# A graph attention layer: scaling the rows of x and the last addition on GpSimd, the shift added by TensorE

## What was changed

For graphs 2 to 7, GpSimd multiplies the rows of x by the inverse roots into xn, in place of the eight activations of ScalarE that also added the shift; TensorE transposes xn as a product with the identity and adds a second product, the broadcast shift column with the identity, into the same PSUM region. GpSimd instead of VectorE adds the two branches in num, for all graphs but the last. The variances of the second norm of a graph and of the first norm of the graph three after it are brought together, so that one set of inverse roots serves both, later in the order of heads; division and statistics on VectorE move from head 1 to head 2, and the statistics of x from head 2 to head 3. The next load of x waits for the scaling in place of the activations. The diff without the declarations:

```diff
@@ -267,6 +268,12 @@
 
         block = ctx.enter_context(nc.Block())
 
+        def out_shift(n):
+
+            if isinstance(n, int) and n >= Bn - 3:
+                return p_shift, n - (Bn - 3) + 1
+            return ln_shift, n + 4
+
         def settle(eng):
 
             eng.sem_inc(waits_met, 1)
@@ -311,8 +318,11 @@
                     sp.dma_start(s1bc[:, 2 * q:2 * q + 2, :],
                                  s1_rows[p:p + 1, 2 * q:2 * q + 2, :].broadcast_to([P, 2, N])).then_inc(s1bc_ld[q], 16)
 
-            def load_x_ln(n, left=None):
-                sp.wait_ge(ln_done, n if left is None else left)
+            def load_x_ln(n):
+                if isinstance(n, int) and n == 2:
+                    sp.wait_ge(ln_done, 1)
+                else:
+                    sp.wait_ge(xr_done, n - 2)
                 sp.dma_start(tiles(x_ln[:, :, :]), nodes(graph(x, n))).then_inc(x_ln_ld, 16)
 
             def store_out(n):
@@ -328,7 +338,7 @@
 
             scores_out(0, 0)
             sp.wait_ge(ln_rest, T - R)
-            load_x_ln(2, 1)
+            load_x_ln(2)
             for t_, v in ((gam, gamma), (bet, beta)):
                 sp.dma_start(t_[:, :], v.rearrange("(a d) -> a d", a=1).broadcast_to([P, F])).then_inc(affine_ld, 16)
 
@@ -357,7 +367,7 @@
         @block.gpsimd
         def _(pool):
             pool.memset(ident[:, :], 0.0).then_inc(ident_zero, 1)
-            pool.memset(minus_half[:, :], -0.5).then_inc(consts, 1)
+            pool.memset(minus_half[:, :, :], -0.5).then_inc(consts, 1)
             pool.wait_ge(ident_zero, 1)
             pool.affine_select(out=ident[:, :], in_=ident[:, :], compare_op=ALU.not_equal, fill=1.0, base=0,
                                pattern=[[-1, P]], channel_multiplier=1).then_inc(consts, 1)
@@ -372,12 +382,12 @@
             def load_adj(n):
                 pool.dma_start(tiles(adj8[:, :, :]), nodes(graph(adj, n))).then_inc(adj_ld, 16)
 
-            def inverse_roots(n, half, roots, negated, done):
-                pool.tensor_tensor(rs[:, half, :], var[:, half, :], minus_half[:, :], ALU.pow).then_inc(roots, 1)
+            def inverse_roots(n, halves, roots, negated, done):
+                pool.tensor_tensor(rs[:, halves, :], var[:, halves, :], minus_half[:, halves, :], ALU.pow).then_inc(roots, 1)
                 pool.wait_ge(roots, n + 1)
-                pool.tensor_scalar(nrs[:, half, :], rs[:, half, :], -1.0, None, ALU.mult).then_inc(negated, 1)
+                pool.tensor_scalar(nrs[:, halves, :], rs[:, halves, :], -1.0, None, ALU.mult).then_inc(negated, 1)
                 pool.wait_ge(negated, n + 1)
-                pool.tensor_tensor(shift[:, half, :], mv[:, half, :, 0], nrs[:, half, :], ALU.mult).then_inc(done, 1)
+                pool.tensor_tensor(shift[:, halves, :], mv[:, halves, :, 0], nrs[:, halves, :], ALU.mult).then_inc(done, 1)
 
             def gen(b, p, h):
 
@@ -397,12 +407,29 @@
             pool.wait_ge(consts, CONSTS)
             for n in range(2):
                 pool.wait_ge(ln_var, n + 1)
-                inverse_roots(n, n, ln_roots, ln_neg, ln_shift)
+                inverse_roots(n, slice(n, n + 1), ln_roots, ln_neg, ln_shift)
             gen(0, 0, 0)
             gen(0, 0, 1)
 
+            def scale_rows(n):
+
+                pool.wait_ge(ln_roots, n + 1)
+                pool.tensor_tensor(xn[:, :, :], x_ln[:, :, :],
+                                   rs[:, 0, :].rearrange("p (t a) -> p t a", a=1).broadcast_to([P, T, F]),
+                                   ALU.mult).then_inc(xr_done, 1)
+
+            def add_up(n, p):
+
+                pool.wait_ge(p_rho, n + 1)
+                pool.wait_ge(p_sub, n + 1)
+                pool.tensor_tensor(num[:, :, :].rearrange("p (t h) c -> p t (h c)", t=T),
+                                   num[:, :, :].rearrange("p (t h) c -> p t (h c)", t=T), summ[p][:, :, :],
+                                   ALU.add).then_inc(p_add, 1)
+
             def batch(b, p, front, post, ahead):
                 for h in range(H):
+                    if h == 2 and post:
+                        add_up(b - 1, 1 - p)
                     if h < H - 2:
                         gen(b, p, h + 2)
                     elif front:
@@ -413,17 +440,19 @@
                     if h == (2 if post else 5) and ahead:
                         pool.wait_ge(mask_ps, (b + 2) * K)
                         load_adj(b + 2)
-                    if h == 2 and post:
-                        pool.wait_ge(p_var, b)
-                        inverse_roots(b - 1, 1, p_roots, p_neg, p_shift)
-                    if h == 3 and ahead:
+                    if h == 3 and not ahead:
+                        pool.wait_ge(p_var, b - (Bn - 3))
+                        inverse_roots(b - (Bn - 2), slice(1, 2), p_roots, p_neg, p_shift)
+                    if h == 4 and ahead:
                         pool.wait_ge(ln_var, b + 3)
-                        inverse_roots(b + 2, 0, ln_roots, ln_neg, ln_shift)
+                        pool.wait_ge(hT_ps, b + 2)
+                        inverse_roots(b + 2, slice(0, 2 if post else 1), ln_roots, ln_neg, ln_shift)
+                        scale_rows(b + 2)
 
             for b in range(Bn):
                 batch(b, b % 2, b < Bn - 1, b > 0, b < Bn - 2)
-            pool.wait_ge(p_var, Bn)
-            inverse_roots(Bn - 1, 1, p_roots, p_neg, p_shift)
+            pool.wait_ge(p_var, 3)
+            inverse_roots(2, slice(1, 2), p_roots, p_neg, p_shift)
 
 
         @block.tensor
@@ -454,7 +483,11 @@
                 last.then_inc(mask_ps, 1)
 
             def h_transpose(n):
-                pe.wait_ge(ln_done, n + 1)
+                scaled = not (isinstance(n, int) and n < 2)
+                if scaled:
+                    pe.wait_ge(xr_done, n - 1)
+                else:
+                    pe.wait_ge(ln_done, n + 1)
                 if not is_zero(n):
                     pe.wait_ge(values_done, n * 2)
                 if not (isinstance(n, int) and n < 3):
@@ -463,7 +496,12 @@
                 for t in range(T):
                     if is_zero(n) and t == R:
                         pe.wait_ge(ln_rest, T - R)
-                    last = nc.tensor.transpose(fps[:, t * P:(t + 1) * P], xn[:, t, :], ident[:, :])
+                    if scaled:
+                        nc.tensor.matmul(fps[:, t * P:(t + 1) * P], xn[:, t, :], ident[:, :], start=True, stop=False)
+                        last = nc.tensor.matmul(fps[:, t * P:(t + 1) * P], shift[:, 0, t:t + 1].broadcast_to([P, P]),
+                                                ident[:, :], start=False, stop=True)
+                    else:
+                        last = nc.tensor.transpose(fps[:, t * P:(t + 1) * P], xn[:, t, :], ident[:, :])
                 last.then_inc(hT_ps, 1)
 
             def scores_on_all(h):
@@ -652,7 +690,7 @@
                 last.then_inc(ln_done, 1)
 
             def unit_out(n, dst, t0=0, t1=T, front=False):
-                act.wait_ge(p_shift, n + 1)
+                act.wait_ge(*out_shift(n))
                 settle(act)
                 act.wait_ge(values_done, (n + 3) * 2 if front else Bn * 2)
                 settle(act)
@@ -692,10 +730,8 @@
                     if post and h == (6 if front else 4):
                         step = lambda: unit_out(b - 1, z_ps, front=front)
                         at = 2
-                    if front and not post and h == 6:
-                        step = lambda: unit_in(b + 2)
                     if front and post and h == 5:
-                        step = lambda: (exps(b + 1, 1 - p), unit_in(b + 2) if ahead else None)
+                        step = lambda: exps(b + 1, 1 - p)
                         at = 2
                     if post and h == (7 if front else 6):
                         step = lambda: out_exp(b - 1)
@@ -766,7 +802,7 @@
                                            mterm_bank(q)[:, c, :], ALU.mult, ALU.add).then_inc(summ_done, 1)
 
 
-            def ln_in(n, source=x_ln, half=0):
+            def ln_in(n, source=x_ln, half=0, both=False):
                 if half:
                     dve.wait_ge(x_second_ld, 16)
                 else:
@@ -781,7 +817,10 @@
                 for t in range(T):
                     v.bn_aggr(mv[:, half, t, :], stats[:, t, :]).then_inc(ln_mv, 1)
                 dve.wait_ge(ln_mv, (n + 1) * T)
-                v.tensor_scalar(var[:, half, :], mv[:, half, :, 1], EPS, None, ALU.add).then_inc(ln_var, 1)
+                halves = slice(0, 2) if both else slice(half, half + 1)
+                if both:
+                    dve.wait_ge(p_mv, (n - 2) * T)
+                v.tensor_scalar(var[:, halves, :], mv[:, halves, :, 1], EPS, None, ALU.add).then_inc(ln_var, 1)
 
             def unit_in_rest():
 
@@ -796,7 +835,7 @@
                                 ALU.mult).then_inc(mask_done, 1)
 
             def unit_out(n, t0, t1):
-                dve.wait_ge(p_shift, n + 1)
+                dve.wait_ge(*out_shift(n))
```

(25 more changed lines are left out.)

## The program it belongs to

```python
h = jnp.maximum(_layernorm(x, axis=-1), 0.0)
Wh = (h @ W).reshape(Bx, Nx, H, HEAD_DIM)
s1 = jnp.einsum('bnhd,d->bnh', Wh, a1)
s2 = jnp.einsum('bnhd,d->bnh', Wh, a2)
e = s1[:, :, None, :] + s2[:, None, :, :] + edge_emb[edge_types]   # edge_types is adj
e = jnp.where(e > 0, e, 0.2 * e)
e = jnp.where((adj == 0)[..., None], jnp.float32(-1000000000.0), e)
alpha = jax.nn.softmax(e, axis=2)
h = jnp.einsum('bijh,bjhd->bihd', alpha, Wh).reshape(Bx, Nx, OUT_F)
hn = (h - mu) * jax.lax.rsqrt(var + LN_EPS) * ln_gamma + ln_beta   # mu, var of h over the features
return x + jax.nn.elu(hn)
```

## The kernel as it stood

| what | value |
| --- | --- |
| time before, median of 3 runs | 506.64 us (505.23 to 508.66) |
| the profiled execution: time, span | 506.28 us, 504.5 us |
| busy share of the span: VectorE, ScalarE, GpSimd, TensorE | 88%, 88%, 78%, 81% |
| GpSimd's power for the inverse roots (line 376), 16 times | 39.9 us busy, 2497 ns each |
| idle before it, waiting for VectorE's two variances | 50.2 us |
| GpSimd's share of g (line 392), 164 times | 331.3 us busy, 2020 ns each |
| ScalarE's share of g (line 616), 340 times | 358.7 us busy, 1146 ns each |
| VectorE's masking of g (line 746), 64 times | 151.2 us busy, 30.2 us idle before it |

### Its profile

One profiled execution on the slowest core, in us unless ns is written; L12 is line 12 of the kernel. 1 busy time (PEld: TensorE's weight loads), 2 busy tenths in 40 slices (PEclk: granted clock), 3 DMA queues, 4 the chain that ended last, 5 costly groups with the idle time before them and its releaser, 6 DMA issues.

```text
span 504.5 us, 15749 instructions
## 1 busy us (share of the span) xinstructions
PE 409.5 (81%) x6586; PEld 400.3 (79%) x6586; DVE 443.8 (88%) x701; ACT 442.4 (88%) x539; POOL 393.2 (78%) x234
## 2 busy tenths in 40 slices
PE   6928989699968998589867999679967999798730
PEld 6728989699958988588866999579967999698730
DVE  4386889998899989999799997999799998997895
ACT  2499699999999998999989999999989999999402
POOL 3189999999997698578987599669997699989601
PEclk9878989979987899799999799879998799899965
DMA  7581769337702753157512873147412062110021
GB/s 135 99 329 14 76 253 157 96 31 137 299 23 68 84 251 128 55 71 149 214 64 86 84 256 126 43 68 123 199 79 84 4 250 89 44 43 1 3 84 42
DMA packets 14899, 56.00 MB, mean 111 GB/s; under 512 B 1648, under 2 KB 2544, under 8 KB 10736
## 3 DMA queue, kind: packets, MB, share of 16 engines
q1 hardware_dynamic: 12656, 46.62, 24.5%
q0 software_dynamic: 2176, 8.39, 16.9%
HBM read 75.71 MB, written 4.46 MB: 159 GB/s over the span
## 4 chain that ended last, share of the span: by engine, by line
DVE 37%; ACT 20%; issue 18%; PE 13%; POOL 9%; DMA 1%; DVEq 1%; ACTq 0%; POOLq 0%
ACT g L616 16%; DVE g L746 10%; POOL g L392 7%; DVE sumg L750 6%; PE acc L517 5%; PE mps L538 4%; DVE xp L855 3%; ACT xn L650 3%; POOL rs L376 2%; PE fps L482 2%; DVE stats L899 2%; DVE agg L892 2%; DVE fps L922 2%; DVE stats L775 2%; DVE num L874 1%
## 5 line engine op out<-in xcount | busy, mean ns | idle before, releaser
L392 POOL TENSOR_SCALAR g<-s1bc,bigs 128x1024 uint8<-128x1024 f32 x164 | 331.3, 2020 | 45.3 <-PE acc L517 20.1
L616 ACT ACTIVATE g<-s1bc,bigs 128x1024 fp8e4<-128x1024 f32 x340 | 358.7, 1146 | 0.0
L517 PE MATMUL acc<-xp,g 128*128 128x102 bf16 x4096 | 218.9, 216 | 29.1 <-DVE g L746 11.0
L517 PEld LDWEIGHTS acc<-xp,g 128*128 128x128 fp8e4 x4096 | 212.7, 101 | 33.1 <-issue 32.2
L746 DVE TENSOR_TENSOR g<-g,mask 128x2048 uint32<-128x2048 uint32 x64 | 151.2, 2363 | 30.2 <-POOL g L392 17.7
L538 PE MATMUL mps<-xp,mask 128*128 128x136 bf16 x1536 | 118.6, 237 | 1.0 <-ACT mask L632 1.0
L538 PEld LDWEIGHTS mps<-xp,mask 128*128 128x128 fp8e4 x1536 | 113.4, 99 | 1.1 <-issue 1.1
L376 POOL TENSOR_TENSOR rs<-var,minus_half 128x8 f32<-128x8 f32 x16 | 39.9, 2497 | 50.2 <-DVE var L912 39.2
L750 DVE TENSOR_REDUCE sumg<-acc 128x272 f32<-128x816 f32 x64 | 63.9, 998 | 0.2
L452 PE MATMUL mps<-pack,adj 128*128 128x32 bf16 x512 | 15.5, 178 | 17.2 <-ACT mask L632 13.4
L452 PEld LDWEIGHTS mps<-pack,adj 128*128 128x128 fp8e4 x512 | 14.5, 98 | 18.7 <-issue 18.7
(11 more groups left out here) (75 smaller groups left out, 302.5 us busy)
## 6 DMA issues: line engine op xcount, KB each, us to landing
s1bc<-s_rows SPq DMA_DIRECT2D x32, 1024.0 KB, 6.6
adj<-in_adj_dram POOLq DMA_DIRECT2D x8, 1024.0 KB, 13.9
x_res<-in_x_dram SPq DMA_DIRECT2D x9, 512.0 KB, 4.0
x_ln<-in_x_dram SPq DMA_DIRECT2D x7, 512.0 KB, 6.5
out_dram<-x_res SPq DMA_DIRECT2D x7, 512.0 KB, 2.8
out_dram<-x_res SPq DMA_DIRECT2D x2, 256.0 KB, 2.0
s_rows<-sT SPq DMA_DIRECT2D x8, 32.0 KB, 3.2
w_sb<-in_L_gnn_W_dram SPq DMA_DIRECT2D x1, 64.0 KB, 3.8
```

The lines of the kernel that those rows point to most:

```text
L392: pool.tensor_scalar(gu8[:, h % NG, j, :], s1bc[:, h, :], BIG, bigs2[p][:, j, h:h + 1], ALU.mult, ALU.add).then_inc(gen_pool, 1)
L517: last = nc.tensor.matmul(acc[h % 2][:, t, 0:CP].rearrange("p (a c) -> p a c", a=PARTS), g8[:, h % NG, j, t * P:(t + 1) * P], xp16[p][:, j ...
L616: nc.scalar.activation(g8[:, h % NG, j, :], s1, ACT.Relu, bias=bigs2[p][:, j, h:h + 1], scale=BIG, saturate=False).then_inc(gen_act, 1)
```

## A guess before measuring

It took ScalarE (55.79 us of a 58 us graph) as the pace, VectorE (53.91) close behind. Saving 2 to 3 us over four or five steady graphs, 8 to 15 us, gave 495 us, range 484 to 508.

## Measured

Change in run time: +1.6%.

The kernel after takes 515.37 us (median of 4 runs, 511.59 to 517.07), the kernel before beside it 507.53 us (505.23 to 508.66). The ratio is 1.0161, with a 95% interval of 1.012 to 1.0202: slower, by about 1.6%. The profiled execution took 517.07 us, with a span of 514.8 us against 504.5 us.

What follows compares the result with a forecast made beforehand.

Steps and rivals of the forecast that it cites:

- with the gaps that VectorE keeps the graph takes 55 to 56 us: Steady graphs: with ScalarE falling to about 52.6 us and VectorE to 51.9, a graph was to take this instead of 58.
- The size of the gain: Steady stretch: 2 to 3 us saved per graph over four or five graphs, 8 to 15 us in all.
- VectorE's term: VectorE in each steady graph: loses the addition, 2.02 us, and falls from 53.91 to 51.9 us busy.
- TensorE's added products: TensorE in each graph: eight more products, about 1.94 us like the eight transpositions, beside a wait it has anyway.
- GpSimd's two operations: Scaling and addition on GpSimd, 1024 and 1088 columns: 2 to 4 us each, leaving it at 46 to 50 us.
- The roots: GpSimd in each graph: loses one of two sets of inverse roots, 2.5 us for the power, and two small steps.
- The strongest way to slower: GpSimd's added work takes 5 us or more or slows VectorE: masking waits, about 518 us; slower by over 1% had 0.15.
- The start: First graphs: less is won there, since GpSimd is already busy for 57.09 of 60 us.

## Review

### Why the prediction was wrong

The main cause: the change moved VectorE's division and the outcome's statistics (4.9 us) from ahead of the masking of head 3 to behind it, into the stretch that ends with the affine, which ScalarE's exponential waits for. The statistics of x lay in that stretch already, and moved one head on. With that order alone, and the roots on GpSimd one head later as it requires, the old kernel took 516.5 us in place of 507.3, as much as the whole change (515.4). With only the 2.4 us of statistics of x taken out of that stretch, to ahead of that masking, the changed kernel took 501.8 us. The scaling alone made the old kernel 1.4 us slower (508.7). The addition on GpSimd and the shared roots were not run by themselves; if the parts add up, they give back about 3 us.

- What bounds the kernel. The prediction took ScalarE's 55.79 us and VectorE's 53.91 us of a 58 us graph as the pace. In the kernel before the two already waited for each other (ScalarE 1.3 us at its exponential of the outcome, VectorE 2.5 us at head 7), and the step from there failed: "with the gaps that VectorE keeps the graph takes 55 to 56 us" sums the busy times of each engine and leaves the order of the work as it was. The diff changed the order as well. In the changed kernel no engine is busy for more than 53.8 us of 58.7, and the graph is a ring of two stretches on two engines: 20.7 us of ScalarE, from its exponential to the g of head 3, and 38.1 us of VectorE, from there to the affine. Before, they were 24.8 and 33.9 us, and the sum was 58.7 as well: a graph in the middle gained nothing. The 4.9 us moved made the second stretch 4.75 us longer with the order alone, and time taken off ScalarE elsewhere comes back as its waits for VectorE (5.4 us a graph).
- The size of the gain, 2 to 3 us a graph, was within reach, but by an order that the prediction did not consider: with the statistics of x ahead of the masking of head 3, a graph takes 55.96 us in place of 58.66. With the scaling alone and the old order it took 57.57.
- VectorE's term was mis-sized. The addition taken off it was 2.02 us, but from one exponential to the next it was busy for 54.56 us before and 53.49 after, 1.07 less: one step before the addition (summ) took 2.12 us in place of 1.28 in the graphs in the middle.
- TensorE's added products were sized at 1.94 us, beside a wait that it has anyway. The doubled transposition took 3.8 to 6.7 us in place of 1.05 to 1.94 (3.8 at a granted clock of 1.00, which is 2.4 GHz; 6.7 at 0.55, most of it at the lower level of 1.2 GHz). In most graphs nothing waited for it; ScalarE, early without its activations, waited 4.4 us for it at the third graph, which came 1.7 us later than before, and 1.0 us at the end of the fourth of the five graphs after it, which took 1.7 us longer than before.
- GpSimd's two operations were sized well, at 2 to 4 us each: the addition takes 2.50 us in the graph shown (4.42 once), the scaling 1.90 us. The Trainium skill, "GPSIMD Engine Reference", section "Elementwise — side-by-side cycle accounting", gives about 2.6 cycles per element for two inputs, by an estimate from its 1.2 GHz 2.4 us for 1088 columns; the trace agrees for the addition. The same estimate for the scaling's 1024 columns is 2.2 us, and the trace has less.
- The roots were mis-sized. One power over 16 columns takes 5.09 us and the negation after it 1.75, together 6.84 us; in the same graph of the kernel before the two separate sets took 1.67 and 0.69 us each, 4.7 us in all. So merging them added 2 us to GpSimd there where the prediction took off 2.5, and over the whole kernel the powers took 39.3 us in place of 39.9. Both steps ended only after a masking of VectorE (2.29 us) that had started with them or ahead of them: with a product in place of the power the same two took 2.38 and 0.25 us. GpSimd went from 44.2 to 53.8 us a graph, not to 46 to 50 (the terms as given sum to 45 to 49). It is not the main cause: with the power made cheap the kernel took 510.2 us and a graph in it still 58.85, with GpSimd waiting 10.8 us for VectorE.
- The last graph. The prediction had no term for it, and it lost 3.5 us: the variance came later, and GpSimd reached its roots one head later, so ScalarE waited 6.3 us for the shift. With VectorE's order alone it waited 5.1 us there and this part lost 2.1 us, so most of this too is the order; the other 1.4 us was not taken apart.
- The strongest way to slower named a time (518 us) near the measured one, by GpSimd's two operations taking 5 us or more, or slowing VectorE's, so that VectorE's masking waits for GpSimd. That the time is near is luck. The two took 2.50 and 1.90 us; VectorE did wait 1.0 to 1.7 us for GpSimd in each graph in the middle, but when the cheap power took that wait away the graph stayed as long. Two maskings were held up by GpSimd's addition: one took 4.59 us beside it, 2.3 us more than alone, and one 3.67. The Trainium skill, "SBUF — State Buffer", section "Who interferes with whom", says that a VectorE operation with two SBUF inputs contends with a GpSimd operation that reads SBUF, and that the order of issue decides which of them waits; these maskings agree, and so do the roots above, which waited for VectorE.
- The start was named as the part with little to win, since GpSimd was already busy for 57 of 60 us. It was a loss: the first of the five graphs behind the start took 61.3 us in place of 57.4. With the scaling alone it took 60.6 us, with VectorE waiting 4.9 us for GpSimd's g; with the order alone 60.2 us. With the statistics of x ahead of the masking of head 3, the changed kernel's took 58.7 us, so 2.6 of the 3.9 us came back with that stretch made shorter; how the rest divides was not taken apart.

### What to carry to other kernels

Sum the stretches between two engines' meeting points, not only each engine's busy time: the graph was set by one stretch of ScalarE without a wait and one of VectorE with 1.5 us of waits, while every engine had 5 us to spare. When a change moves an operation to another place in an engine's order, ask which wait stood between the old place and the new one; work that fills a wait is free, the same work behind it is paid in full (here 2.4 us moved into a wait of 2.4 us shortened the graph by 2.8). An operation given to a helper engine can force its consumers to a later place, and that shift can cost more than the operation saved: the addition took 2.0 us off VectorE, and the later division went with it.

### What the runs showed of the hardware that was not expected

A small operation on GpSimd could last until a VectorE masking beside it had ended, and its own time came on top. In the kernel before, the power on 8 columns took 1.67 us where it began together with a masking (of 2.34 us, at 224.52), and 3.68 us where the masking had begun 0.14 us earlier:

```profile
224.52 1.67 POOL L376 TENSOR_TENSOR rs<-var,minus_half 128x8 f32<-128x8 f32 x1 [3.21 <-DVE var L912]
...
340.32 2.29 DVE L746 TENSOR_TENSOR g<-g,mask 128x2048 uint32<-128x2048 uint32 x1
340.46 3.68 POOL L376 TENSOR_TENSOR rs<-var,minus_half 128x8 f32<-128x8 f32 x1 [3.87 <-DVE var L912]
```

The powers on 16 columns in the kernel after took 4.95 to 5.10 us, each begun with a masking or just behind it (where the two began within 0.01 us of each other, it went either way in these runs). With a product in place of the power, the same operation still took 2.13 to 2.38 us, while the product on 16 columns that makes the shift, with no masking beside it, took 0.22 us. So about 2.2 us of the 5.09 are the masking, and the power itself takes some 2.9 us (an estimate: 5.09 less 2.38 plus 0.22), less than twice the 1.67 us of 8 columns. The same shows in the negation, 1.75 us behind a masking and 0.24 us with none beside it, and in the addition, 2.50 us or, begun just behind a masking, 4.40 to 4.59 us (seven times in all, six of them with the cheap power).

GpSimd's scaling of 1024 columns with one operand broadcast along each row took 1.89 to 1.90 us in all six graphs of the kernel after, less per column than its addition of two full operands (1.85 against 2.30 ns).
